# Routing stage of a mixture-of-experts kernel rebuilt: sorted group maxima, an expert scan, one-hots split between VectorE and ScalarE

## The diff under test

In the routing block (line numbers of the version before are those of the listing above):

- The four best groups are found by sorting the 8 group scores of a token (MAX8) and marking the first four (MATCH_REPLACE8), in place of comparing each with each.
- The mask of chosen experts is written once, as bf16.
- TensorE makes 7 tiles of `qkv` before the sums, not 10; the totals per expert come ahead of the running sums and have their own semaphore; 14 half tiles of `qkv` stand between the one-hot products, one to each group of eight.
- The prefix sum over experts is one scan instruction, in place of six pairs.
- Chosen slots are lifted above the others by 65536 through one more matmul with a scaled identity, in place of a multiplication by the mask.
- The final scaling of the weights moves to ScalarE, 16 instructions.
- The one-hots over places are made for eight choices at once by one VectorE comparison of 1024 columns and one scaled copy on ScalarE; those over blocks are made by VectorE, one by one as before, for all 128 pairs. GpSimd makes none.

```diff
+CHOSEN = 65536
...
-        NOH, POOL = 10, 5
-        w_qkv, sums, order, bias = late.w_qkv, late.sums, late.order, late.bias
+        NOH, EIGHT = 3, 8
...
+        oh_1, oh_p = (x[:, :].bitcast(FP16).rearrange("p (i k c) -> p i k c", i=2, k=EIGHT) for x in (ta, tb))
+        oh_b2 = sbuf(ctx, nc, "d_oh_b", [P, NOH - 1, EIGHT, NLOAD], FP16)
+        oh_b = [oh_b2[:, 0], oh_b2[:, 1],
+                sc[:, :, :].rearrange("p n e -> p (n e)").bitcast(FP16)[:, 0:EIGHT * NLOAD]
+                .rearrange("p (k c) -> p k c", k=EIGHT)]
...
+        QKV_FIRST = 7
+        SCALE_AHEAD = {9 + a: range(0, 3) if a == 0 else range(2 * a + 1, 2 * a + 3) for a in range(7)}
+        SCALE_AHEAD[NT] = range(15, NT)
...
-        def one_hots(eng, E, j, ready):
-            if j >= NOH:
-                eng.wait_ge(oh_used, j - NOH + 1)
-            E.tensor_scalar(oh_p[:, j % NOH, :], iota[:, 0:P], pos[:, 0, j:j + 1],
-                            tok_id[:, j // 8:j // 8 + 1], ALU.is_equal, ALU.mult).then_inc(ready, 1)
...
-            sp.wait_ge(w_ready, 1)
+            sp.wait_ge(w_ready, NT)
...
-            pool.wait_ge(pos_ready, 1)
-            for j in range(POOL - 1, NT * 8, POOL):
-                one_hots(pool, nc.gpsimd, j, oh_ready_pool)
...
+            def weights():
+                act.wait_ge(sum_ready, 1)
+                for n in range(NT):
+                    nc.scalar.activation(w[:, n, :], picked[:, n, :], ACT.Copy,
+                                         scale=wsum[:, n:n + 1]).then_inc(w_ready, 1)
+            def scale(i):
+                act.wait_ge(oh_equal, i + 1)
+                if i >= 2:
+                    act.wait_ge(oh_used, (i - 1) * EIGHT)
+                nc.scalar.activation(oh_p[:, i % 2], oh_1[:, i % 2], ACT.Copy,
+                                     scale=tok_id[:, i:i + 1]).then_inc(oh_scaled, 1)
+            for n in range(NT + 1):
+                if n == QKV_FIRST:
+                    weights()
+                for i in SCALE_AHEAD.get(n, ()):
+                    scale(i)
+                if n == NT:
+                    continue
                 act.wait_ge(qkv_ready, n + 1)
                 nc.scalar.activation(qkv1[:, n, :].rearrange("p (a c) -> p a c", a=2),
                                      ps_qkv[:, n % 2, :, 0:384], ACT.Copy).then_inc(qkv_copied, 1)
-            act.wait_ge(warm_set, 1)
-            nc.scalar.activation(warm[:, :], warm[:, :], ACT.Silu).then_inc(warm_set, 1)
+            nc.scalar.activation(warm[:, :], late.bias[:, 0:1], ACT.Silu)
...
-            tt(gs[:, :, :].rearrange("p n g -> p (n g)"), hi[:, :, 0], lo[:, :, 1], ALU.add)
-            gg = [P, NT * NG, NG]
-            mine = gs[:, :, :].rearrange("p n (g a) -> p (n g) a", a=1).to_broadcast(gg)
+            tt(gs[:, :, 0:NG], hi[:, :, 0].rearrange("p (n g) -> p n g", g=NG),
+               lo[:, :, 1].rearrange("p (n g) -> p n g", g=NG), ALU.add)
             for i in range(NT):
-                sl = slice(i * NG, (i + 1) * NG)
-                others = gs[:, i:i + 1, :].to_broadcast([P, NG, NG])
-                a = ta[:, :].rearrange("p (x h) -> p x h", h=NG)[:, sl]
-                b = tb[:, :].rearrange("p (x h) -> p x h", h=NG)[:, sl]
-                ch.did(V.tensor_tensor(a, others, mine[:, sl], ALU.is_ge))
-                ch.did(V.tensor_tensor(b, others, mine[:, sl], ALU.is_gt))
+                ch.did(V.max(g8[:, i, :], gs[:, i, 0:NG]))
             ch.last()
-            for x, y in ((ta, 0), (tb, 1)):
-                x4 = x[:, :].rearrange("p (n g) -> p n g", g=NG * NG)
-                o = order[:, y:y + 1].rearrange("p a g h -> p a (g h)").to_broadcast([P, NT, NG * NG])
-                tt(x4, x4, o, ALU.mult)
-            tt(ta[:, :], ta[:, :], tb[:, :], ALU.add)
-            ch.step(V.tensor_reduce(gm[:, :, :].rearrange("p n g -> p (n g)"),
-                                    ta[:, :].rearrange("p (x h) -> p x h", h=NG), AX.X, ALU.add))
-            ch.step(V.tensor_scalar(gm[:, :, :], gm[:, :, :], float(TOPG), None, ALU.is_lt))
+            ch.step(V.memset(g8[:, :, TOPG:8], -3e38))
+            for i in range(NT):
+                ch.did(V.match_replace(gr[:, i, :], g8[:, i, :], gs[:, i, :], 3e38))
+            ch.last()
+            tt(gm[:, :, :], gs[:, :, 0:NG], gr[:, :, 0:NG], ALU.not_equal)
...
-            tt(sel[:, :, :], tmp, rep, ALU.not_equal)
-            V.tensor_copy(selb[:, :, :], sel[:, :, :]).then_inc(sel_ready, 1)
-            tt(w[:, :, :], sc[:, :, :], sel[:, :, :], ALU.mult)
-            ch.step(V.tensor_reduce(wsum[:, :], w[:, :, :], AX.X, ALU.add))
-            ch.step(V.tensor_scalar(wsum[:, :], wsum[:, :], 1e-20, None, ALU.add))
-            ch.step(V.reciprocal(wsum[:, :], wsum[:, :]))
-            ch.step(V.tensor_scalar(wsum[:, :], wsum[:, :], RSCALE, None, ALU.mult))
-            V.tensor_tensor(w[:, :, :], w[:, :, :],
-                            wsum[:, :].rearrange("p (n a) -> p n a", a=1).to_broadcast([P, NT, NE]),
-                            ALU.mult).then_inc(w_ready, 1)
-            ch.did(V.tensor_scalar(pad_row[:, :], iota[:, :], float(P), pad_id[:, 1:2], ALU.mult, ALU.add))
-            dve.wait_ge(cum_ready, 1)
+            V.tensor_tensor(selb[:, :, :], tmp, rep, ALU.not_equal).then_inc(sel_ready, 1)
+            dve.wait_ge(sel_ready, 1)
+            tt(picked[:, :, :], sc[:, :, :], selb[:, :, :], ALU.mult)
+            dve.wait_ge(tot_ready, 1)
             ch.step(V.tensor_scalar(nb[:, 0, :], ps_tot[:, 0:NE], (P - 1) / 2, 1.0 / P, ALU.add, ALU.mult))
             ch.step(V.tensor_scalar(nb[:, 0, :], nb[:, 0, :], 2.0 ** 23, None, ALU.add))
             ch.step(V.tensor_scalar(nb[:, 0, :], nb[:, 0, :], -2.0 ** 23, 1.0, ALU.add, ALU.max))
-            src = 0
-            for k in range(6):
-                a, b = nb[:, src, :], nb[:, 1 + k % 2, :]
-                ch.did(V.tensor_copy(b[:, 0:1 << k], a[:, 0:1 << k]))
-                tt(b[:, 1 << k:NE], a[:, 1 << k:NE], a[:, 0:NE - (1 << k)], ALU.add)
-                src = 1 + k % 2
-            incl, base = nb[:, src, :], nb[:, 3 - src, :]
+            ch.step(V.tensor_tensor_scan(nb[:, 1, :], ones[:, :], nb[:, 0, :], 0.0, ALU.mult, ALU.add))
+            incl, base = nb[:, 1, :], nb[:, 2, :]
             ch.did(V.tensor_copy(last[0:1, :], incl[0:1, :]))
+            tt(base, incl, nb[:, 0, :], ALU.subtract)
+            ch.step(V.tensor_scalar(base, base, float(P), 1.0, ALU.mult, ALU.add))
+            ch.step(V.tensor_reduce(wsum[:, :], picked[:, :, :], AX.X, ALU.add))
+            ch.step(V.tensor_scalar(wsum[:, :], wsum[:, :], 1e-20, None, ALU.add))
+            ch.step(V.reciprocal(wsum[:, :], wsum[:, :]))
+            V.tensor_scalar(wsum[:, :], wsum[:, :], RSCALE, None, ALU.mult).then_inc(sum_ready, 1)
             for c in range(2):
-                tt(ta[:, c * NE:(c + 1) * NE], incl, blk_id[:, c:c + 1].to_broadcast([P, NE]), ALU.is_le)
+                ch.did(V.tensor_tensor(ta[:, c * NE:(c + 1) * NE], incl, blk_id[:, c:c + 1].to_broadcast([P, NE]),
+                                       ALU.is_le))
+            ch.last()
             ch.step(V.tensor_reduce(be[:, :], ta[:, 0:2 * NE].rearrange("p (c e) -> p c e", c=2),
                                     AX.X, ALU.add))
             ch.step(V.tensor_scalar(be[:, :], be[:, :], NE - 1.0, None, ALU.min))
             V.tensor_copy(be_i[:, :], be[:, :]).then_inc(be_ready, 1)
-            tt(base, incl, nb[:, 0, :], ALU.subtract)
-            ch.step(V.tensor_scalar(base, base, float(P), 1.0, ALU.mult, ALU.add))
+            dve.wait_ge(cum_ready, 1)
...
             tt(val[:, :, :], ps_cum[:, :, :].rearrange("p a (n e) -> p (a n) e", e=NE),
                base.rearrange("p (a e) -> p a e", a=1).to_broadcast([P, NT, NE]), ALU.add)
-            tt(val[:, :, :], val[:, :, :], sel[:, :, :], ALU.mult)
             for i in range(NT):
                 ch.did(V.max(v8[:, i, :], val[:, i, :]))
             ch.last()
             ch.step(V.tensor_scalar(slot_i[:, :], v8[:, :, :].rearrange("p n k -> p (n k)"),
-                                    -1.0, None, ALU.add))
+                                    -1.0 - CHOSEN, None, ALU.add))
             ch.did(V.tensor_scalar(pos_i[:, 0, :], slot_i[:, :], P - 1, None, ALU.bitwise_and))
             ch.step(V.tensor_scalar(pos_i[:, 1, :], slot_i[:, :], 7, None, ALU.logical_shift_right))
             V.tensor_copy(pos[:, :, :], pos_i[:, :, :]).then_inc(pos_ready, 1)
             dve.wait_ge(pos_ready, 1)
-            for j in range(NT * 8):
-                if j % POOL != POOL - 1:
-                    one_hots(dve, V, j, oh_ready)
+            for i in range(NT):
+                if i >= 2:
+                    dve.wait_ge(oh_scaled, i - 1)
+                k8 = [P, EIGHT, P]
+                V.tensor_tensor(oh_1[:, i % 2], iota[:, 0:P].rearrange("p (a c) -> p a c", a=1).to_broadcast(k8),
+                                pos[:, 0, i * EIGHT:(i + 1) * EIGHT].rearrange("p (k a) -> p k a", a=1)
```

(97 more changed lines are left out.)

## The program it belongs to

```python
logits = x @ gate_weight.T                                   # T x 64
scores = sigmoid(logits)
s4c = scores + e_bias
per_group = s4c.reshape(T, 8, 8)
group_scores = top_k(per_group, 2)[0].sum(-1)
group_idx = top_k(group_scores, 4)[1]                        # 4 of 8 groups
group_mask = one_hot(group_idx, 8).sum(1)
tmp = where(repeat(group_mask, 8, axis=1) > 0, s4c, 0.0)
topk_idx = top_k(tmp, 8)[1]                                  # 8 experts per token
topk_w = take_along_axis(scores, topk_idx, axis=1)
topk_w = topk_w / (topk_w.sum(-1, keepdims=True) + 1e-20) * 2.5
# then for every expert e:
out += (silu(x @ wg[e].T) * (x @ wu[e].T)) @ wd[e].T * w_full[:, e, None]
```

## Baseline

| | us |
|---|---|
| median of 3 runs | 1276.29 |
| lowest, highest | 1274.44, 1278.06 |
| profiled execution, its own time | 1277.78 |
| profiled execution, span | 1276.0 |

### One profiled run, no edit

One profiled execution on the slowest core, in us unless ns is written; L12 is line 12 of the kernel. 1 busy time (PEld: TensorE's weight loads), 2 busy tenths in 40 slices (PEclk: granted clock), 3 DMA queues, 4 the chain that ended last, 5 costly groups with the idle time before them and its releaser, 6 DMA issues. The chain is left out here.

```text
span 1276.0 us, 23197 instructions
## 1 busy us (share of the span) xinstructions
PE 1167.7 (92%) x6703; PEld 789.1 (62%) x6704; DVE 771.5 (60%) x2921; ACT 469.8 (37%) x1048; POOL 570.8 (45%) x638
## 2 busy tenths in 40 slices
PE   7679999999999999987986699999999999999945
PEld 3356666666666666545643477777777777777734
DVE  6486565656566666423889465656565655566536
ACT  4215454545455444543310143333333433333300
POOL 3323132222220000014049677777777777777710
PEclk9799999999999999999887799999999999999968
DMA  7401031121112000111050345646484456675377
GB/s 229 85 10 33 18 58 28 29 36 40 29 29 48 21 21 20 39 33 38 18 153 5 106 125 182 212 135 212 135 261 151 146 180 197 201 218 161 109 287 323
DMA packets 82469, 139.01 MB, mean 109 GB/s; under 512 B 32936, under 2 KB 53289, under 8 KB 80297
## 3 DMA queue, kind: packets, MB, share of 16 engines
q1 hardware_dynamic: 59302, 76.97, 20.7%
q0 software_dynamic: 18432, 56.65, 14.2%
q10 hardware_dynamic: 4616, 3.91, 1.0%
HBM read 102.85 MB, written 34.24 MB: 107 GB/s over the span
## 5 line engine op out<-in xcount | busy, mean ns | idle before, releaser
L672 DVE CUSTOM_DVE_ANT_0 a_masked<-a_ps_s,a_mask 128x512 bf16<-128x512 f32 (+3 forms) x512 | 230.0, 487 | 158.7 <-PE a_ps_s L831 154.9
L1696 PE MATMUL e_ps_gu<-e_w_gu,e_xT 128*128 x768 | 264.8, 467 | 2.4 <-DVE e_xT L1583 2.3
L588 ACT ACTIVATE a_probs<-a_ps_e 128x512 f32<-128x512 f32 (+1 forms) x384 | 188.2, 527 | 121.0 <-PE a_ps_e L851 119.9
L1529 POOL DMA_INDIRECT y<-e_y,dst x192 | 195.4, 1018 | 64.0 <-issue 43.9
L177 POOL DMA_INDIRECT yn<-rows,inv x192 | 194.4, 1013 | 64.0 <-issue 48.5
L1583 DVE COPY e_xT<-e_ps_xT 128x256 f32<-128x256 f32 x192 | 81.5, 425 | 202.3 <-PE e_ps_xT L1684 201.7
L1716 PE MATMUL e_ps_y<-e_w_d,e_hT 88*128 x768 | 198.6, 381 | 1.2 <-ACT e_y L1553 1.2
L1696 PEld LDWEIGHTS e_ps_gu<-e_w_gu,e_xT 128*128 128x128 f32 x768 | 133.5, 190 | 70.3 <-issue 20.6
L1553 ACT ACTIVATE e_y<-e_ps_y,e_weight 128x256 f32<-128x256 f32 x192 | 91.0, 474 | 178.4 <-PE e_ps_y L1716 178.4
L831 PE MATMUL a_ps_s<-a_kT,a_qT 72*128 72x512 bf16 (+3 forms) x512 | 131.3, 301 | 12.5 <-DVE a_headmax L672 11.2
L848 PE MATMUL a_ps_e<-a_qT,a_kT 75*128 75x512 bf16 (+3 forms) x512 | 140.8, 303 | 2.1 <-ACT a_probs L588 1.8
(11 more groups left out here) (212 smaller groups left out, 1624.0 us busy)
## 6 DMA issues: line engine op xcount, KB each, us to landing
e_w_gu<-e_gu SPq DMA_DIRECT2D x64, 352.0 KB
qkv<-y SPq DMA_DIRECT2D x16, 1024.0 KB, 9.9
e_w_d<-e_down SPq DMA_DIRECT2D x64, 176.0 KB
a_qT<-qk_parts SPq DMA_DIRECT2D x48, 192.0 KB
qk_parts<-a_stage SPq DMA_DIRECT2D x16, 256.0 KB, 2.6
yn<-rows,inv POOLq DMA_INDIRECT x192, 3.0
y<-e_y,dst POOLq DMA_INDIRECT x192, 2.8
rows<-c_xn SPq DMA_DIRECT2D x16, 128.0 KB, 1.7
```

The costliest lines, as they stand in the source:

```text
L588: nc.scalar.activation(probs[:, i % HKV, UCOL[u]:UCOL[u + 1]], ps_e[:, (i * 3 + u) % 2, 0:w], ACT.Exp, scale=SCALE0).then_inc(exp_done, 1)
L672: ins = V.tensor_tensor_reduce(masked[:, n % 2, c:c + w], ps_s[:, n % 2, c:c + w], mask[:, T - w:T], 1.0, -3e38, ALU.add, ALU.max, headmax ...
L1529: pool.indirect_dma_start(t["y8"], bass.IndirectOffsetOnAxis(dst[:, j:j + 1], 0), y[:, j % NY, :], None).then_inc(y_out[j % NY], 16)
L1696: ins = nc.tensor.matmul(ps_gu[:, j % 2, 0:2 * INTER1], xT[:, j % 2, k * P:(k + 1) * P], w_gu[:, bass.ds(expert & (NW - 1), 1), k, :].rear ...
```

## A guess before measuring

The prediction took one chain in the routing block to set the time: VectorE's selection, the one-hots, then decoding. Savings of about 12 us (selection) and 6 us (one-hots), together 18, gave 1258.5 us, range 1253.5 to 1264.

## Timing with the edit

| | before | changed |
|---|---|---|
| median, us (6 runs each) | 1278.36 | 1264.09 |
| lowest, highest, us | 1274.44, 1281.63 | 1260.85, 1268.28 |
| profiled execution, its own time, us | 1277.78 | 1264.08 |
| profiled execution, span, us | 1276.0 | 1262.3 |

The account below looks back on a forecast made before the run.

Parts of the forecast that it names:

- The selection of experts: VectorE's routing chain up to the first one-hots: about 12 us saved, so the one-hots begin near 642.
- The ranking of groups: Group ranking in the selection: sorts and replacements take an estimated 4.3 us instead of 9.75, saving 5.5.
- The removed cast, prefix pairs, mask product and weight product, and the wait for the totals: In the selection: cast 0.6, six prefix pairs 1.7, mask product 1.25, weight product 1.15 and idle 1.67 us go.
- The rate of the one-hots on VectorE: One-hot phase: VectorE does all, one comparison and eight block rows, 2.65 us a tile, 42 us for 16.
- The step that failed: One-hot phase: ScalarE's copy, near 1.1 us, hides behind VectorE and delays TensorE by about 1 us at the end.
- The term: One-hot phase: VectorE's 42 us replace the 48.9 us paced by GpSimd; 6 us saved.
- The danger named, TensorE at half clock through the one-hots: One-hot phase: a tile costs 4.5 us, 72 us for all; kernel ends near 1287 us; given little weight.
- the likelier case of the forecast: One-hot phase: only a few tiles are slow on TensorE, costing 2 to 4 us; called likelier, no number given.

## Review

### Why the direction was right and the gain smaller than forecast

**What made the kernel faster.** The selection of experts, a serial chain on VectorE, became shorter. Its stretch from the start of the routing to the first one-hot went from 43.1 to 30.6 us, 12.5 of the 13.7 us that the span lost. The forecast was about 12. With the selection changed alone the routing was 13.8 us shorter, and the kernel took 1260.6 us where the one before took 1276.3; in that profile 4.0 us lie ahead of the routing and are not its gain.

**The ranking of groups** was put at 4.3 us after; it took 4.2. The removed cast, prefix pairs, mask product and weight product, and the wait for the totals, were put at 6.4 us together; the stretch in which they lay became 6.9 us shorter.

**The rate of the one-hots on VectorE** was put at 2.65 us a tile and 42 us in all; it was 2.58 us, and with VectorE's waits 43.0 us from first to last. One comparison of 1024 columns took 1.22 us, like every other product of two tensors of that length. The Trainium skill, "VectorE: DVE Perf Modes", section on the TRN2 errata, gives (N + 151)/0.96 ns for an fp32 sum of two tensors; an estimate from it for N = 1024 is 1224 ns. The trace agrees with 1222 ns, also for this comparison, whose column numbers and output are 16-bit and whose positions are fp32.

**The step that failed** is the overlap taken for granted in the one-hots: "ScalarE's copy, near 1.1 us, hides; at the end it delays TensorE by about 1 us. Saved: 6 us". This copy multiplies the one-hots by the token number, a scaling. Its duration is right (1.15 us), but it doesn't hide, because ScalarE also copies the projections, in program order. It scales two tiles and then copies one projection, so the first scaling of each pair stands behind such a copy. The copy waits for a half projection on TensorE, that half waits for its turn behind the products of the tile before, and the next tile's products wait for the scaling. That circle takes 5.50 us for two tiles against 5.15 on VectorE. It never lets TensorE make good its late start, so the last product comes 3.7 us behind VectorE's last one-hot, where about 1 us was forecast; VectorE shows it as a wait of 3.51 us. The term gave 3.1 us instead of 6. Putting the scaling ahead of the copy, nothing else, cut the wait to 0.46 us and the routing by 4.8 us: VectorE's one-hots ended 1.7 us sooner, and the last product followed 0.7 us behind them instead of 3.7. Three executions of that kernel took 1254.8 to 1258.4 us; a fourth took 2986 us, which no run explains. That this lies about where the change as it stood was forecast (1258.5) is in part luck: in its profile only 4.8 of the 9.3 us that the span lies below the changed kernel's are the routing. The new one-hots alone, with four half projections in between instead of 14, shortened the routing by 7.8 us.

**The danger named, TensorE at half clock through the one-hots,** came only for the first tiles, the likelier case of the forecast. One half projection took 2.93 us and one 1.89 at the start of the phase, the rest 1.48 to 1.56. The granted clock of the phase was 0.92 against 0.70 before, and 1.00 from the fourth tile on. The slow first ones made TensorE late, but with the scaling ahead of the copy it had caught up by the seventh tile.

**Not in the forecast: about 2 us given back by the experts,** 572.2 us instead of 570.1. It lies in their first products: 2.71, 2.71 and 1.94 us after the change, 2.71, 1.45 and 1.45 before, in both cases after 7.3 us without a matmul. The granted clock was 0.50 in the products of 2.71 us and 1.00 in those of 1.45. With that gap filled by matmuls whose results aren't used the first took 1.45 us and the experts 568.8 us. Over six kernels the experts took 568.8 us with no slow product, 569.9 to 570.4 with one, 571.2 with two and 572.2 here. So the slow clock after the gap is shown as the place of the loss. That the change itself causes one more slow product isn't shown: with the selection changed alone and with the scaling put first one was slow, with the one-hots changed alone two. The Trainium skill, "TensorE: Matmul & The Clock Gate", Part 1 on the clock gate, says that the count of slow matmuls at a start varies from run to run of the same kernel. No kernel here was profiled twice, so that isn't tested; if it holds, these 2 us are chance.

**The base.** The forecast of 1258.5 us was counted from 1276.3, the median of three runs; the six runs compared with the change have 1278.4. Counted as a difference, 18 us were forecast and 14.3 measured (13.7 by the spans). Of the 4.3 us missing in the spans 2.9 are the one-hots and 2.1 the experts, while the selection and the stretch ahead of the routing gave 0.7 more than forecast.

### What to carry to other kernels

Before a helper engine's time is written off as hidden, list what else stands in that engine's queue and what each entry waits for: if one of them waits for the consumer of the helper's own result, the two engines run in a circle, and where its length is above every engine's own work it sets the pace. Its signature in a timeline is a strictly regular period above every engine's own work, and a small wait on the producer. Here moving one instruction ahead in the queue, with no work left out, was worth 4.8 us.

### What the runs showed of the hardware beyond that

- MAX8 over 8 columns took 1.19 us for 16, 74 ns each; over 64 columns 2.13 us, 133 ns each. Value load and MATCH_REPLACE8 together took 145 ns over 16 columns and 195 ns over 64 from start to start: shortening the row from 64 to 8 or 16 columns saves less than half.
- GpSimd needed 0.87 us for a one-hot of 128 columns and 0.97 us for one of 196, nearly the same; VectorE took 0.18 us for the latter from start to start. With one pair in five on GpSimd and four on VectorE the two ended within 0.5 us of each other, and TensorE's idle time was mostly put down to GpSimd (14.5 of 16.6 us).
- With ten more half projections between the products (the selection alone) the granted clock of the one-hot phase was 1.00 where it had been 0.70, and a half took 1.5 us instead of 2.7 to 2.9: the additional work on TensorE did not lengthen the phase (47.9 us from the first product to the last, 49.2 before).
